# An expectation-maximisation layer and a pruned depthwise/pointwise layer: the crossing between them, and who does what in the depthwise stage

### What is the reference?

```python
# x: (16, 512, 64, 64) f32; bases: (1, 512, 64)
# layer 0
f = _gn(x).reshape(B, 512, 4096); b = l2norm(bases, axis=1)
for _ in range(3):
    attention = softmax(einsum('bcn,bck->bnk', f, b), axis=2)
    b = l2norm(einsum('bcn,bnk->bck', f, l1norm(attention, axis=1)), axis=1)
x = x + einsum('bck,bnk->bcn', b, attention)
# layer 1
h = depthwise3x3(_gn(x), dw_w) + dw_b
h = prune(relu(bn1(h)), 4.0)          # a channel whose maximum is below 4 becomes 0
h = conv1x1(h, pw_w) + pw_b
x = x + prune(relu(bn2(h)), 0.001)
```

### Which lines change?

- `moments` is divided. The four products of the update with the denominator (`cross_moments`) go ahead of `gram_base`; the four with the sums no longer wait for `gram_product`. The moments move to bank 3, the product of the Gram matrix to bank 2.
- Four pairs stand ahead of piece 0, not five, in banks of their own; two of them stand ahead of the moments. The bases are split in two parts, tile 0 first. Three groups of keep-warm matmuls (4, 6 and 6) are dropped, the last one has 12, not 14.
- ScalarE writes the rims, behind the high half of each piece.
- Pieces 5, 7, 9 and 11 get their middle tap from TensorE, as pieces 0 to 4, 6, 8 and 10 do.
- GpSimd builds the diagonals of tiles 2 and 3 in parts, one behind each of eight pieces.
- High and low half of a piece are exchanged by one pair of DMAs, and TensorE waits for both ahead of the piece.

```diff
@@ -40,9 +40,7 @@
 WARM_SPLIT = 3
-WARM_GRAM = 4
-WARM_RECON = 6
-WARM_IMAGE = 14
+WARM_IMAGE = 12
 ROWS = 16
@@ -79,7 +77,7 @@
 
-        return (1, 7) if n < NR or (n < (T - 1) * NR and n % 2 == 0) else (1, MID_TAP, 7)
+        return (1, 7) if n < (T - 1) * NR else (1, MID_TAP, 7)
 
@@ -93,8 +91,8 @@
 
-    PAIR_BANK = [(0, 2, 6, 0, 2)[q] if q < LEAD else 6 for q in range(NQ)]
-    PAIR_FREE = [q - 2 if 3 <= q <= LEAD else max(q, 0) if q > LEAD else 0 for q in range(NQ)]
+    PAIR_BANK = [(0, 6, 4, 2)[q] if q < NR else 6 for q in range(NQ)]
+    PAIR_FREE = [0 if q < NR else 2 if q == NR else q for q in range(NQ)]
     AHEAD = 5
@@ -239,8 +237,8 @@
         dw_ps = [banks[:, 2 * i:2 * i + 2, :].rearrange("p a (h w) -> p (a h) w", w=WW) for i in range(3)]
-        q_ps, gb_ps = banks[:, 1, 0:P], banks[:, 5, :]
-        mom_ps, gmom_ps = banks[:, 5, 0:3 * T], banks[:, 5, 64:64 + 3 * T]
+        q_ps, gb_ps = banks[:, 1, 0:P], banks[:, 2, :]
+        mom_ps, gmom_ps = banks[:, 3, 0:3 * T], banks[:, 3, 64:64 + 3 * T]
         up_ps = banks[:, 6, :]
@@ -314,6 +312,8 @@
         bhi_ok = sem("bhi_ok", STAGES)
+        bhi_rest = sem("bhi_rest", 1)
+        blo_rest = sem("blo_rest", 1)
         blo_ok = sem("blo_ok", STAGES)
@@ -342,8 +342,7 @@
         tsw_in = sem("tsw_in", 1, 32)
-        sw_hi = [ctx.enter_context(nc.semaphore(f"sw_hi{i}")) for i in range(SWAP_SLOTS)]
-        sw_lo = [ctx.enter_context(nc.semaphore(f"sw_lo{i}")) for i in range(SWAP_SLOTS)]
+        sw_in = [ctx.enter_context(nc.semaphore(f"sw_in{i}")) for i in range(SWAP_SLOTS)]
         ihi_ok = sem("ihi_ok", T * NR)
@@ -401,15 +400,12 @@
                 k, r = n % SWAP_SLOTS, j * ROWS
-                sp.wait_ge(ihi_ok, nth(ihi_ok, b, n + 1))
+                sp.wait_ge(img_ok, nth(img_ok, b, n + 1))
                 sp.wait_ge(rim_ok, nth(rim_ok, b, n + 1))
...
                     sp.wait_ge(dwp_ok, nth(dwp_ok, b, n - SWAP_SLOTS + 1))
-                sp.dma_start(swap[0:H, k, 0], img16[H:P, 0, r + HR:r + ROWS + 2, :]).then_inc(sw_hi[k], 16)
-                sp.dma_start(swap[H:P, k, 0], img16[0:H, 0, r:r + HR + 2, :]).then_inc(sw_hi[k], 16)
-                sp.wait_ge(img_ok, nth(img_ok, b, n + 1))
-                sp.dma_start(swap[0:H, k, 1], img16[H:P, 1, r + HR:r + ROWS + 2, :]).then_inc(sw_lo[k], 16)
-                sp.dma_start(swap[H:P, k, 1], img16[0:H, 1, r:r + HR + 2, :]).then_inc(sw_lo[k], 16)
+                sp.dma_start(swap[0:H, k], img16[H:P, :, r + HR:r + ROWS + 2, :]).then_inc(sw_in[k], 16)
+                sp.dma_start(swap[H:P, k], img16[0:H, :, r:r + HR + 2, :]).then_inc(sw_in[k], 16)
 
@@ -483,15 +479,20 @@
                         pool.wait_ge(dwp_ok, nth(dwp_ok, b - 1, (T - 2 + t + 1) * NR))
-                    if t > 1:
+                    for i in range(4):
+                        diagonal_part(t, i)
+
+
+                def diagonal_part(t, i):
+                    s, w = i // 2, i % 2
+                    if t > 1 and i == 0:
                         pool.wait_ge(dwp_ok, nth(dwp_ok, b, (t - 1) * NR))
-                    for s in range(2):
-                        for w in range(2):
-                            ins = pool.tensor_tensor(diag[:, t % 2, s, :, w, :],
-                                                     fold[:, 0:H].unsqueeze(1).to_broadcast([P, NPE, H]),
-                                                     taps_hl[:, s, t, w, :].unsqueeze(2).to_broadcast([P, NPE, H]),
-                                                     ALU.mult)
-                    ins.then_inc(diag_ok, 1)
+                    ins = pool.tensor_tensor(diag[:, t % 2, s, :, w, :],
+                                             fold[:, 0:H].unsqueeze(1).to_broadcast([P, NPE, H]),
+                                             taps_hl[:, s, t, w, :].unsqueeze(2).to_broadcast([P, NPE, H]),
+                                             ALU.mult)
+                    if i == 3:
+                        ins.then_inc(diag_ok, 1)
 
@@ -512,11 +513,11 @@
                         n = t * NR + j
-                        if j == 0 and 0 < t < T - 1:
-                            diagonals(t + 1)
                         pool.wait_ge(hhi_ok, nth(hhi_ok, b, n + 1))
...
                                            hid[:, 2 * j:2 * j + 2, t, 0, :], ALU.subtract).then_inc(hlo_ok, 1)
+                        if NR // 2 <= n < NR // 2 + 2 * NR:
+                            diagonal_part(2 + (n - NR // 2) // NR, (n - NR // 2) % NR)
 
@@ -594,6 +595,17 @@
                                ACT.Identity, scale=s_c[:, t:t + 1]).then_inc(ihi_ok, 1)
+                if n == 0:
+                    act.wait_ge(c_rim, nth(c_rim, b, 3))
+                edge = rim_hl[:, t, :]
+                if j == 0:
+                    act.activation(flat16[:, :, 0:PW + 1], edge.unsqueeze(2).to_broadcast([P, 2, PW + 1]), ACT.Identity)
+                if j == NR - 1:
+                    act.activation(flat16[:, :, (HH + 1) * PW + 1:(HH + 2) * PW],
+                                   edge.unsqueeze(2).to_broadcast([P, 2, PW - 1]), ACT.Identity)
+                act.activation(seam16[:, :, top + 1:end + 1, :],
+                               edge.unsqueeze(2).unsqueeze(3).to_broadcast([P, 2, end - top, 2]),
+                               ACT.Identity).then_inc(rim_ok, 1)
 
@@ -649,6 +661,13 @@
                     act.activation(logit[g % 2], logit[g % 2], ACT.Exp, scale=1.0 / BASE_SCALE).then_inc(exp_ok, 1)
+
+
+                def take_attn(g):
+                    act.wait_ge(tra_ok, nth(tra_ok, b, g + 1))
+                    act.activation(aT[:, g * GRP:(g + 1) * GRP, :],
+                                   tr_ps[g % 2].rearrange("p (i n) -> p i n", n=P),
+                                   ACT.Identity).then_inc(aTa_ok, 1)
 
@@ -690,13 +709,11 @@
 
-                        for g in range(2, NG):
-                            act.wait_ge(tra_ok, nth(tra_ok, b, g + 1))
-                            act.activation(aT[:, g * GRP:(g + 1) * GRP, :],
-                                           tr_ps[g % 2].rearrange("p (i n) -> p i n", n=P),
-                                           ACT.Identity).then_inc(aTa_ok, 1)
+                        take_attn(2)
                         act.wait_ge(base_ok, nth(base_ok, b, s + 1))
-                        act.activation(bT[:, 0, :], base, ACT.Identity).then_inc(bhi_ok, 1)
+                        act.activation(bT[:, 0, 0:P], base[:, 0:P], ACT.Identity).then_inc(bhi_ok, 1)
+                        act.activation(bT[:, 0, P:C], base[:, P:C], ACT.Identity).then_inc(bhi_rest, 1)
+                        take_attn(3)
 
@@ -894,7 +911,7 @@
                     dve.wait_ge(bhi_ok, nth(bhi_ok, b, s + 1))
-                    dve.tensor_tensor(bT[:, 1, :], base, bT[:, 0, :], ALU.subtract).then_inc(blo_ok, 1)
+                    dve.tensor_tensor(bT[:, 1, 0:P], base[:, 0:P], bT[:, 0, 0:P], ALU.subtract).then_inc(blo_ok, 1)
 
@@ -907,20 +924,27 @@
 
-            def params_c(b):
+            def rest_low(b):
+                dve.wait_ge(bhi_rest, nth(bhi_rest, b, 1))
+                dve.tensor_tensor(bT[:, 1, P:C], base[:, P:C], bT[:, 0, P:C], ALU.subtract).then_inc(blo_rest, 1)
+
+
+            def rims_c(b):
                 dve.wait_ge(c_pow, nth(c_pow, b, 1))
                 dve.tensor_tensor(rim, mean, s_c, ALU.mult).then_inc(c_rim, 1)
-                dve.tensor_tensor(tap_v, taps[:, :, 1:9:3], s_c.unsqueeze(2).to_broadcast([P, T, 3]), ALU.mult)
                 dve.wait_ge(c_rim, nth(c_rim, b, 1))
                 dve.tensor_copy(rim16, rim).then_inc(c_rim, 1)
+                dve.wait_ge(c_rim, nth(c_rim, b, 2))
+                dve.tensor_copy(rim_hl[:, :, 0], rim16)
+                dve.tensor_tensor(rim_hl[:, :, 1], rim, rim16, ALU.subtract).then_inc(c_rim, 1)
+
+
+            def params_c(b):
+                dve.tensor_tensor(c1n, tsum, rim, ALU.mult).then_inc(c_rim, 1)
+                dve.tensor_tensor(tap_v, taps[:, :, 1:9:3], s_c.unsqueeze(2).to_broadcast([P, T, 3]), ALU.mult)
                 dve.tensor_tensor(rim_v, taps[:, :, 1:9:6], rim.unsqueeze(2).to_broadcast([P, T, 2]), ALU.mult)
-                dve.tensor_tensor(c1n, tsum, rim, ALU.mult).then_inc(c_rim, 1)
-                dve.wait_ge(c_rim, nth(c_rim, b, 3))
-                dve.tensor_copy(rim_hl[:, :, 0], rim16)
-                dve.tensor_tensor(rim_hl[:, :, 1], rim, rim16, ALU.subtract)
-                dve.tensor_tensor(c1n, c1n, c1[:], ALU.add).then_inc(c_rim, 1)
                 dve.wait_ge(c_rim, nth(c_rim, b, 4))
-                dve.sem_inc(c_par, 1)
+                dve.tensor_tensor(c1n, c1n, c1[:], ALU.add).then_inc(c_par, 1)
 
@@ -933,28 +957,11 @@
 
-            def rim_c(b, n):
-                t, j = n // NR, n % NR
-                if n == 0:
-                    dve.wait_ge(c_par, nth(c_par, b, 1))
-                if t > 0:
-                    dve.wait_ge(dwp_ok, nth(dwp_ok, b, (t - 1) * NR + min(j + 2, NR)))
```

(75 more changed lines are left out.)

### What does the profiler show before the change?

How to read it: one execution, slowest core, us unless ns; L and a number is a source line. 1 busy time by engine, 2 the same in 40 slices (tenths; PEclk the granted TensorE clock), 3 DMA queues, 4 the chain that set the end, 5 groups by cost and what they waited for, 6 DMA issues and landing times.

```text
span 723.1 us, 16656 instructions; the slowest of 8 cores (714.1 to 723.1 us)
## 1 busy us (share of the span) xinstructions
PE 623.4 (86%) x7237; PEld 346.8 (48%) x7237; DVE 471.0 (65%) x726; ACT 352.9 (49%) x483; POOL 178.6 (25%) x126
## 2 busy tenths in 40 slices
PE   0444878989899998889977969989999998999994
PEld 0423854765434444434434864847634444444441
DVE  3789682625558999874668874526367999913333
ACT  0457451212217776766645752212225677685553
POOL 1441113222003553410310402232002635420000
PEclk9965999999889999999999999999979999999998
DMA  8800010004154432703525230003154532103333
GB/s 240 288 3 1 3 61 1 3 2 119 56 160 119 138 108 58 239 14 116 175 76 215 68 110 2 3 1 99 44 153 134 147 107 57 40 1 117 116 117 116
DMA packets 28410, 65.56 MB, mean 91 GB/s; under 512 B 5898, under 2 KB 14130, under 8 KB 26930
## 3 DMA queue, kind: packets, MB, share of 16 engines
q1 hardware_dynamic: 27760, 64.35, 28.6%
q10 hardware_dynamic: 578, 0.15, 0.1%
HBM read 35.82 MB, written 17.83 MB: 74 GB/s over the span
## 4 chain that ended last, share of the span: by engine, by line
PE 55%; DVE 31%; ACT 5%; issue 4%; DMA 4%; POOL 0%; DVEq 0%; ACTq 0%
PE banks L1374 14%; DVE banks L968 8%; PE banks L1227 8%; PE banks L1347 8%; PE banks L1262 7%; DVE feat L996 4%; PE banks L1269 3%; PE banks L1276 3%; DVE bn_s L764 3%; PE banks L1316 2%; DVE pad L930 2%; PE banks L1243 2%; PE banks L1315 2%; DMA pad<-x 2%; DVE feat L905 2%
## 5 line engine op out<-in xcount | busy, mean ns | idle before, releaser
L1374 PE MATMUL banks<-pix,w 128*128 128x512 f16 x768 | 172.3, 385 | 1.5 <-ACT work L605 1.0
L1347 PE MATMUL banks<-pad,diag 64*64 64x512 f16 x624 | 143.1, 383 | 2.5 <-DMA att<-pad 2.5
L1349 PE MATMUL banks<-att,diag 64*64 64x512 f16 x624 | 143.2, 383 | 0.0
L1351 PE MATMUL banks<-att,diag 64*64 64x512 f16 x624 | 143.2, 383 | 0.0
L1353 PE MATMUL banks<-pad,diag 64*64 64x512 f16 x624 | 143.2, 383 | 0.0
L1374 PEld LDWEIGHTS banks<-pix,w 128*128 128x128 f16 x768 | 75.6, 100 | 93.3 <-issue 6.5
L518 POOL TENSOR_TENSOR pix<-work,pix 128x1024 f16<-128x1024 f32 x32 | 68.2, 2132 | 143.4 <-ACT pix L613 143.4
L968 DVE SCALAR_TENSOR_TENSOR banks<-feat,small,banks 128x1024 f32<-128x1024 f32 (+1 forms) x80 | 101.6, 1272 | 1.4
L1347 PEld LDWEIGHTS banks<-pad,diag 64*64 64x64 f16 x624 | 65.1, 108 | 67.3 <-issue 10.2
L623 ACT ACTIVATE att<-banks,c,i 128x512 f32<-128x512 f32 x64 | 49.3, 776 | 61.9 <-PE banks L1374 46.8
L605 ACT ACTIVATE work<-banks,small 128x1024 f32<-128x1024 f32 x32 | 35.7, 1115 | 72.9 <-DVE banks L968 72.9
(11 more groups left out here) (202 smaller groups left out, 1091.1 us busy)
## 6 DMA issues: line engine op xcount, KB each, us to landing
stage<-x SPq DMA_DIRECT2D x32, 512.0 KB, 4.7
y<-feat SPq DMA_DIRECT2D x64, 256.0 KB, 2.2
att<-pad SPq DMA_DIRECT2D x128, 82.5 KB, 2.2
pad<-x SPq DMA_DIRECT2D x3, 2048.0 KB, 12.1
stage<-x SPq DMA_DIRECT2D x2, 2048.0 KB, 9.6
stage<-x SPq DMA_DIRECT2D x2, 1024.0 KB, 9.9
att<-x SPq DMA_DIRECT2D x1, 2048.0 KB, 24.2
feat<-x SPq DMA_DIRECT2D x1, 2048.0 KB, 22.4
```

The lines of the kernel that those rows point to most:

```text
L1347: mm(out[1][0:H], diag[0:H, t % 2, ws, i, 0, :], img16[0:H, xs, r + HR:r + ROWS, dx:dx + WW], start=first, stop=end)
L1349: mm(out[1][H:P], diag[0:H, t % 2, ws, i, 1, :], swap[0:H, k_sw, xs, dy:dy + HR, dx:dx + WW], start=first, stop=end)
L1351: mm(out[0][0:H], diag[H:P, t % 2, ws, i, 1, :], swap[H:P, k_sw, xs, dy:dy + HR, dx:dx + WW], start=first, stop=end)
L1374: ins = mm(pw_ps[n], w16[:, t, ws, u * P:(u + 1) * P], hid[:, j, t, hs, :], start=(t == 0 and ws + hs == 0), stop=(t == T - 1 and ws == 1))
```

### How long did it take before?

| | before |
|---|---|
| median of 3 runs | 721.29 us |
| profiled execution | 724.79 us |
| its span, slowest core | 723.1 us |
| TensorE busy | 623.4 us (86%) |
| VectorE busy | 471.0 us (65%) |
| ScalarE busy | 352.9 us (49%) |
| GpSimd busy | 178.6 us (25%) |
| chain that ended last | PE 55%, DVE 31%, ACT 5%, issue 4%, DMA 4% |
| exchange of half images, att<-pad | x128, 82.5 KB each, 2.2 us from issue to landing |

### What did the forecast say?

It took TensorE's queue to delay piece 0 and VectorE to limit the pieces, with TensorE the bound afterwards. Terms summed to 7 to 9 us an image, 16 us in all: 705 us, range 696 to 715 (8 in 10).

### What happened to the run time?

Run time went down by 2.9%.

The kernel after takes 701.69 us (median of 4 runs), the kernel before 722.09 us in the same comparison: 20.4 us less, ratio 0.9706 with a 95% interval of 0.967 to 0.9742. The forecast was 705 us.

The account below looks back on a forecast made before the run.

Parts of the forecast that it names:

- the crossing: Run-up to piece 0 in each image: TensorE's own queue delays it; shortening that gains about 8 us, less 1 to 2.
- the pieces: Depthwise pieces: VectorE, busy 19.79 of 20 us, sheds four middle taps and rims; 1 to 2 us an image gained.
- all that goes: Queue ahead of piece 0: a fifth pair, 16 more keep-warm matmuls and a pair waiting for a bank disappear.
- The first piece at half clock: Piece 0 of each image: the clock is low behind the moments, giving back 1 to 2 us of the 8.
- TensorE becomes the bound: Depthwise pieces: with added taps TensorE needs 6.4 us at most for seven taps, VectorE about 5.2 us.
- 6.4 us named as the most: TensorE's time for a piece of seven taps: 21 passes and four matmuls of a pair.
- 1 to 2 us an image: Depthwise pieces: the gain left of the 5 us and the rims that VectorE loses.
- What VectorE loses: Depthwise pieces: four middle taps, 5.2 us, and all rims leave VectorE; 1 to 2 us an image remain as gain.
- Joining the exchanges costs nothing: Exchange of a piece's high and low halves: joining them adds no time, as they have two pieces of room.
- The other side: First pieces at half clock eat the crossing's gain, added taps cost 5 us: about 727 us; slower given 0.06.

### Why was the prediction right, and where it was not?

The prediction said: 16 us less, 705 us; half of that an image, from the crossing, and a little from the pieces. Measured were 20.4 us less, 701.69 us.

**The crossing: the place and the size were right.** The prediction took the late start of the first depthwise piece for a matter of TensorE's queue: shorten what stands there, and the piece starts about 8 us sooner in each image, less 1 to 2. The piece started 7.9 and 7.2 us sooner, 14.7 / 14.6 us behind the bases and not 22.5 / 21.8, and that is the main cause of the outcome: 15.1 of the 18.8 us between the spans. In before, TensorE reached the piece with no idle time, over 3 us behind the exchange. Now the queue and the exchange end within some 0.2 us of each other on 11 of the 16 crossings, and on the others TensorE waits 1.5 us for the exchange.

What shortened the queue can be read from rows, here of before, slowest core:

```profile
185.19 1.10 PE L1291 MATMUL banks<-work 128*128 128x512 f32 x2 [1.67 <-ACT att L695]
...
188.25 0.38 PE L1298 MATMUL banks<-small,work 128*128 128x1 f32 x2
...
192.06 0.60 PE L1306 MATMUL banks<-small,gavg 128*128 128x12 f32 x2 [0.26 <-DVE small L860]
```

At full clock, as an estimate, 18 keep-warm matmuls less give 3.9 us; one pair less, four matmuls at 0.32 us, 1.3; the moments with four products done ahead of the bases 1.6 (3.8 us from the first product to the group sums, now 2.2); the product with the Gram matrix, which no longer waits for the turned attention, 0.7 (0.9 us behind the bases, now 0.2). That is 7.5 us. The half clock ahead of the piece was hardly shorter: 8.5 / 6.8 us in before, 6.8 / 6.8 after, worth 0.9 us in the first image and nothing in the second. So the gain is for the most part work and waits taken out of the queue, and not a clock that is low for less time.

**What the prediction did not see: the cut of the keep-warm matmuls pays only beside the new order.** It counted them as part of "all that goes". With those alone removed from the old kernel it took 720.11 us against 720.55 us, ratio 0.9996, as the half clock then lasted 13.7 us in both images. With the whole change in place it stayed at 6.8 us. In the old order four pairs stand between the moments and the twelve matmuls, in the new one two. With the order new and 18 more matmuls in one place ahead of the first piece the kernel took 708.34 us: 12 of the 20 us are there already, those of the pieces among them. With the cut as well, 701.69 us. With only the moments put back in their old place it took 704.73 and 705.54 us; the half clock lasted 8.5 / 10.2 us, and the low half of the first piece came 1.8 and 2.5 us later, and so did the start of the piece. Why the half clock lasts as long as it does in each order is not settled, and neither the pair moved into a piece nor the product with the Gram matrix was tried alone.

**The first piece at half clock: it did not come.** The prediction gave back 1 to 2 us for it. The clock was up again when the piece began; its steps were 0.21 us apart. It was the twelve remaining keep-warm matmuls that saw to it: without them the first piece began no sooner, since its exchange lands only then, its steps were 0.42 us apart, and the kernel took 706.31 us. This sets the present limit too: the exchange lands about 0.1 us ahead of the first matmul, so that a shorter queue alone would gain next to nothing. So the crossing gave 15.1 us, where the prediction, with 2 to 4 us taken off for the two images, had 12 to 14.

**The pieces: "TensorE becomes the bound" misread the kernel before.** The prediction took VectorE, busy 19.79 of 20 us late in the stage, for what held the pieces, and expected TensorE to take over. TensorE held them already: over the whole stage of depthwise matmuls it was idle for 2.9 / 3.7 us in before, and nine of the ten pieces behind the first followed each other at 5.96 us, or 5.29 where TensorE has six taps. The backlog of VectorE showed in the main in one place, the twelfth piece, which took 8.65 us, with the 1.83 us wait that the prediction had read; on 14 of 16 stages the clock was also at half speed for 3.4 us there, which it no longer is. After the change twelve pieces take 5.96 us each, under the 6.4 us named as the most, and TensorE is idle for 1.3 / 1.3 us. VectorE is still busy 18.77 of 20 us there; its low halves take 1.54 us and not 1.28. In the last four pieces it has three taps, 3.93 us, and behind those of the first a low half, and TensorE waits for exchanges ahead of the last two. The stage did not get shorter (87.6 / 88.8 us before, 88.6 / 88.4 after), as it took in the fifth pair and twelve more passes: what the removed waits gave, they took.

**The net gain of "1 to 2 us an image": wrong place, near size.** It came out as 3.0 us in the first image and 1.1 in the second, 4.1 in all where 2 to 4 were expected, and only behind the stage. VectorE's last tap comes 2.3 us sooner, 93.6 us after the stage's start, not 95.9. In the first image VectorE goes on to the statistics of the second, for which TensorE waits among its pointwise matmuls. The waits of TensorE over the pointwise stage of the first image, core 3, first before (290 to 402 us), then after (285 to 392 us):

```profile
PE banks L1213 <- DVE small L768: 5.5, 3, 2.6
...
PE banks L1218 <- DVE small L777: 1.3, 2, 0.6
PE banks L1374 <- ACT work L605: 1.0, 2, 0.6
```

```profile
PE banks L1218 <- DVE small L785: 3.8, 2, 2.8
PE banks L1223 <- DVE small L794: 1.3, 2, 0.6
```

The two waits for the statistics fall from 6.8 to 5.1 us, and the wait for ScalarE's hidden piece, 1.0 us, is gone. In the second image nothing follows, and 1.1 us is left. That the earlier last tap is what shortens these waits is read from the traces of two kernels and was not tried alone.

**What VectorE loses: both parts count.** With the middle taps of four pieces put back the kernel took 706.49 us, with the rims put back 707.60 and 709.44 us, each with the whole rest of the change in place. The prediction had them for one gain of which most stays unused; in the new arrangement either of them, put back, costs 5 us or more. Both kernels lose it where TensorE waits for exchanges in the last pieces: the stage took 90.3 / 90.2 us with the taps put back and 91.4 / 91.2 us with the rims, not 88.6 / 88.4. That a late low half now holds a whole piece, as the joined exchange is waited for ahead of it, is likely part of this, but was not tried alone.

**Not settled.** "Joining the exchanges costs nothing", as the prediction had it, was not tried alone. The landing went from 2.2 to 2.9 us, and TensorE waits 1.2 us for exchanges in the first image's stage. Nor were the diagonals in parts tried alone.

**The other side**, about 727 us from a half clock through the first pieces and 5 us of added taps, did not come: the clock was up in time, and the added taps bought back more than their 2.6 us an image, as the kernel took 706.49 us without them.

### What carries over to other kernels?

Ahead of a stage that waits for a long chain, count what TensorE still has to do there, and take products, pairs and waits out of that queue. When filler is taken out, look at how long the clock stays low before and after: here a cut worth 3.9 us at full clock gave about 1, as the half clock lasted up to twice as long. Filler is right where it fills a wait that another engine or a transfer sets, and only as long as that wait: here, of three counts tried, 12 matmuls were best, 0 cost some 7 us and 30 some 8. And when an engine is relieved, follow it past the end of the stage: what it does next may be what the bound engine waits for.

### What did the runs show of the hardware?

- The clock fell during or just behind the moments, 16 to 24 f32 matmuls of one column, in every variant (on one crossing of the old order with fewer keep-warm matmuls ahead of them), although TensorE's records show it almost always busy there. It then stayed at half of full speed for 13.7 us in the old order with fewer keep-warm matmuls, and for 6.8 us in the new order, medians of eight cores; single crossings had from 3.4 to 20.5 us. The steps are 0.42 us apart at one level and 0.21 to 0.22 at the other. The Trainium skill, "TensorE: Matmul & The Clock Gate", Part 1, gives 426.7 ns and 215.7 ns from start to start for 512 columns at 1.2 and 2.4 GHz; these steps of 0.42 us and of 0.21 to 0.22 agree. The matmuls of a pair do not come as close together, 0.54 us apart at one level and 0.32 at the other.
- VectorE's low half, which reads two operands from SBUF, took 1.28 us in the median of before and 1.54 in after, up to 1.90, while its tap of the same size stayed at 1.29 us in both. In after GpSimd's diagonal parts can stand where the low halves are, as its timeline shows beside the 1.90 us at 247.73 us:

```profile
245.52 2.13 POOL L517 TENSOR_TENSOR pix<-work,pix 128x1024 f16<-128x1024 f32 x1 [3.09 <-ACT pix L625]
247.62 0.93 POOL L490 TENSOR_TENSOR diag<-fold,taps_hl 128x448 f16<-128x448 f32 x1
```

  The Trainium skill, "SBUF — State Buffer", section "Who interferes with whom", says that a VectorE instruction with two SBUF inputs contends with a GpSimd instruction that reads SBUF, that casts may do so as well, and that one with a single SBUF input outside the two-port modes does not. This case agrees: the taps, with one operand in PSUM, kept their 1.29 us, and a rim's cast went from 0.25 to 2.19 us. Whether parting the diagonals has a price on VectorE is open: with the same parts, but the rims or the middle taps put back, the median of the low half was 1.35 us. Writing the rims by ScalarE, 0.35 to 0.39 us for each seam and never more, avoids the slow casts.
